# Negated maxima brought to the second score operand by 32x32 turns and small DMAs instead of TensorE transposes

### What is the reference?

```
B, LX, LY = (2, 512, 512);  E, H = (256, 16);  HD = 16;  FF = 1024   # sizes of origin; the inputs are (128, 128, 256)
h = _ln(x, ln1_g, ln1_b)
q = (h @ sa_wq + sa_bq).reshape(Bx, Lx, H, HD) * scale      # k and v alike; rope on q and k
a = _attn(q, k, v, causal=True).reshape(Bx, Lx, E)          # softmax(q k^T) v for each head
x = x + (a @ sa_wo + sa_bo)
...  # the same with q from _ln(x, ln2), k and v from the context y, not causal
h = _ln(x, ln3_g, ln3_b)
x = x + (gelu(h @ fc1_w + fc1_b) @ fc2_w + fc2_b)
# second layer: hidden_states = x, target_hidden_states = context
scores = jnp.einsum('bsd,btd->bst', hidden_states, target)
ti = jnp.einsum('bst,btd->bsd', softmax(scores), target)
out = jnp.tanh(jnp.concatenate([hidden_states, ti], -1) @ trans_W + trans_b) + hidden_states
```

### Which lines change?

The maxima no longer go into the queries. DVE writes them to a small tile of its own, `z` (128 partitions x 4 groups x 32 columns, of which 4 are used and the others are zero), and turns it in 32x32 blocks into `zt` (`zt_s`, `zt_c`). After this turn the 4 rows of maxima that belong to a block of 32 queries lie on the first 4 partitions of that block. SP copies them from there into the rows MX of `qtm` (partitions 19, 51, 83, 115) with four DMAs, one for each block (`max_rows`). `qtm` itself is now a second eviction by ACT of the first turn of the queries, and it has two buffers. PE's steps `trqm_s` and `trqm_c` are gone; `p2s` and `p2c` wait for the DMAs.

All else is the same work, in another order. The steps have other places and lags: PE has 28 steps a slot, `p2s` and `pv_s` run one slot later than before (u - 2), so do `pv_c`, `y_c`, `trx3`, `kvc`, `trkc`, `trq_c`, `p1c`, `trk_s`, `trq_s`, `f2a` and others; `p2c` stays at u - 3, `fy` at u - 7. The banks are dealt out anew: `qk`, `f1a`, `kvc`, `vcw`, `trf` now use A1; `trq_s`, `trkc`, `fy`, `y_c` use A0; `pv_s`, `pv_c`, `y_s`, `trx2`, `trx3`, `trfa` use B0. `sc` is used in the order p2s, p1c, p1s, p2c. Waits that others imply are left out, and `f2` starts its sums with the other half of the chunks. The scratch for DMA descriptors is set to 8192 bytes.

```diff
-        qtm = {c: sb(f"qtm_{c}", [P, G, P]) for c in "sc"}
+        qtm = {c: ring(f"qtm_{c}", [P, G, P], 2) for c in "sc"}
+        z, zt = [{c: sb(f"{name}_{c}", [P, G, 32]) for c in "sc"} for name in ("z", "zt")]
+        zd_s, zd_c = [[sem(f"zd_{c}{i}") for i in range(2)] for c in "sc"]
 # SP
+            def max_rows(c, t, landed):
+                for i in range(G):
+                    sp.dma_start(qtm[c][t % 2][MX:P:32, :, 32 * i:32 * i + 32],
+                                 zt[c][32 * i:32 * i + G, :, :]).then_inc(landed[t % 2], 16)
+            def zd_c_(t):
+                if live(t):
+                    need(sp, s["zt_c"], done(t))
+                    max_rows("c", t, zd_c)
 # PE
-            def trqm_s(at):
-                if live(at):
-                    after(at, (("tqk", 1, 2),), (("ghib", 1, -3),))
-                    transposes(A0, qz["s"].rearrange("p h e -> p (h e)"), G).then_inc(s["trqm_s"], 1)
-            def trqm_c(at):
...
+            def p2s_(t):
+                if live(t):
+                    need(pe, zd_s[t % 2], 64 * (t // 2 + 1))
+                    need(pe, s["exp_c"], 4 * done(t - 2))
+                    heads(kt["s"][t % NB["kt_s"]], qtm["s"][t % 2], 2 * HD, False)
+                    diagonal_mask(mask_t_bf).then_inc(s["p2s"], 1)
 # DVE
             def maxima(c, signal):
                 for h in range(2):
-                    out = qz[c].rearrange("p (g r) e -> p r g e", r=G)[:, 2 * h:2 * h + 2, :, MX]
+                    out = z[c][:, :, 0:G].rearrange("p g r -> p r g")[:, 2 * h:2 * h + 2, :]
+            def turned(c, signal):
+                dve.transpose(zt[c][:, :, :].rearrange("p g a -> p (g a)"),
+                              z[c][:, :, :].rearrange("p g b -> p (g b)")).then_inc(signal, 1)
 # ACT
+            def qtm_s_(t):
+                if live(t):
+                    copy(qtm["s"][t % 2][:, :, :], per_k(A0, 2 * E), s["qtm_s"])
 # the lists of every engine, as PE's:
-                p1s((i, u - 1))
-                trqm_c((i, u - 3))
...
+                p2s_(u - 2)
+                pv_c_(u - 4)
...
```

More of the change, by code:

```diff
@@ L224, in build, with live, live_pair, steps @@
         N_CST = 16 * (1 + 8 + 5 + 6 + 1 + 10)
[L226 to L237, removed]
+        def live(t):
+            return 0 <= t < TILES
+        def live_pair(t):
+            return 1 <= t <= TILES
+        def steps(slot, extra):
+            for u in range(TILES + extra):
+                slot(u)
         block = ctx.enter_context(nc.Block())
@@ L290, in load_c @@
[L290 to L305, removed]
@@ L315, in _ @@
+            steps(slot, 9)
             for q in st_o:
@@ L351, in _ @@
             pe.wait_ge(st_setup, 1)
[L353 to L361, removed]
             def transposes(out, src, count):
@@ L602, in trkc @@
-            def trkc(at):
-                if live(at):
-                    pe.wait_ge(s["addkc"], n(at))
-                    transposes(A1, kcz[:, :, :].rearrange("p h e -> p (h e)"), G).then_inc(s["trkc"], 1)
-            def slot(i, u):
-                p1s((i, u - 1))
-                trqm_c((i, u - 3))
-                f1a((i, u - 4))
-                qk((i, u))
-                trfa((i, u - 7))
-                p2c((i, u - 3))
-                vcw((i, u - 3))
-                fy0((i, u - 7))
-                fy((i, u - 7))
-                f2a((i, u - 4))
-                trqm_s((i, u - 1))
-                pv_c((i, u - 3))
-                trq_s((i, u))
-                p2s((i, u - 1))
-                kvc((i, u - 2))
-                y_c((i, u - 3))
-                pv_s((i, u - 1))
-                trkc((i, u - 2))
-                trq_c((i, u - 2))
-                f2b((i, u - 4))
-                trk_s((i, u))
-                y_s((i, u - 1))
-                trx3((i, u - 3))
-                trf((i, u - 6))
-                trx2((i, u - 1))
-                p1c((i, u - 2))
-                fs((i, u - 6))
-                vs((i, u))
-                f1b((i, u - 3))
-                qc((i, u - 1))
@@ L642, in _ @@
+            steps(slot, 7)
         @block.vector
@@ L1135, in _, with fatt_t_, ftan_ @@
-            steps(act, slot)
+            def fatt_t_(t):
+                if live(t):
+                    need(act, s["trfa"], done(t))
+                    copy(fatt_t[:, :], B0[:, 0:P], s["fatt_t"])
+            def ftan_(t):
+                if live(t):
+                    need(act, s["fy"], done(t))
+                    if t >= TILES - 4:
+                        need(act, s["fout"], done(t - 1))
+                    act.activation(fpre[:, :], A0[:, 0:E], ACT.Tanh).then_inc(s["ftan"], 1)
@@ L1138, in _ @@
+            steps(slot, 8)
         @block.gpsimd
```

1119 lines of the change are left out of this document (590 added, 529 removed).

### What does the profiler show before the change?

The page is one execution under the profiler, slowest core; times in us unless marked ns, Lnnn a source line. Parts: engine busy times, 40 slices in busy tenths (PEclk is TensorE's granted clock), DMA queues, the critical chain, the costliest instruction groups (busy, mean ns, idle before and its releaser), DMA issues.

```text
span 3375.6 us, 98793 instructions
## 1 busy us (share of the span) xinstructions
PE 3233.6 (96%) x40908; PEld 2750.2 (81%) x40908; DVE 2440.5 (72%) x5068; ACT 2211.2 (66%) x4737; POOL 1447.4 (43%) x2180
## 2 busy tenths in 40 slices
PE   3799999999999999999999999999999999999997
PEld 2588888888888888888888888888888888888886
DVE  3577777777777777777777777777777777777773
ACT  0367667666666666676676676666666766766764
POOL 0344444444444444444444444444444444444431
PEclk7799999999999999999999999999999999999998
DMA  3000000000000000000000000000000000000000
GB/s 89 20 16 21 27 20 21 27 20 22 25 21 26 21 21 27 21 21 27 20 21 27 21 21 27 20 25 22 21 27 21 21 27 21 20 27 21 21 13 10
DMA packets 83132, 79.62 MB, mean 24 GB/s; under 512 B 11904, under 2 KB 82432, under 8 KB 82688
## 3 DMA queue, kind: packets, MB, share of 16 engines
q1 hardware_dynamic: 82688, 73.30, 7.3%
HBM read 56.49 MB, written 16.78 MB: 22 GB/s over the span
## 4 chain that ended last, share of the span: by engine, by line
PE 86%; DVE 5%; POOL 4%; issue 3%; SPq 0%; ACT 0%; DMA 0%; DVEq 0%; POOLq 0%; ACTq 0%
PE sc L396 13%; PE A L365 12%; PE B L370 8%; PE B L372 6%; PE B L371 6%; PE B L444 4%; POOL kcf L1144 4%; PE C L370 3%; PE A L370 3%; PE C L371 3%; PE A L371 3%; PE C L372 3%; PE A L372 3%; PE A L455 3%; PE A L583 3%; PE B L365 3%
## 5 line engine op out<-in xcount | busy, mean ns | idle before, releaser
L1144 POOL TENSOR_TENSOR kcf<-tkc,rope_c 128x256 f32<-128x256 f32 x128 | 125.0, 976 | 671.5 <-DVE tkc L737 671.5
L750 DVE TENSOR_REDUCE qkz<-sc 128x8 f32<-128x1024 f32 x256 | 301.7, 1220 | 51.0 <-PE sc L386 51.0
L1008 ACT ACTIVATE pt_s<-sc 128x512 f32<-128x512 f32 x512 | 264.4, 602 | 105.2 <-PE sc L386 105.2
L750 DVE TENSOR_REDUCE qcz<-sc 128x8 f32<-128x1024 f32 x256 | 300.4, 1216 | 0.0
L1008 ACT ACTIVATE pt_c<-sc 128x512 f32<-128x512 f32 x512 | 264.5, 604 | 7.4 <-PE sc L396 5.9
L1149 POOL TENSOR_TENSOR rstd<-bmv,eps_t 128x1 f32<-128x1 f32 x384 | 84.0, 219 | 429.8 <-DVE bmv L720 429.8
L1144 POOL TENSOR_TENSOR qkf<-tqk,rope_c 128x512 f32<-128x512 f32 x128 | 211.6, 1653 | 121.2 <-DVE tqk L734 121.2
L365 PE MATMUL A<-ident,qkz 128*128 128x128 f32 x1536 | 240.8, 280 | 15.2 <-DVE qkz L794 7.9
L1151 POOL TENSOR_TENSOR rstd<-rstd,mhalf 128x1 f32<-128x1 f32 x384 | 234.4, 610 | 30.1
L974 ACT COPY kt_c<-A 128x512 f32<-128x512 f32 x128 | 75.1, 587 | 245.5 <-PE A L365 245.5
L1144 POOL TENSOR_TENSOR qcf<-tqc,rope_c 128x256 f32<-128x256 f32 x128 | 93.3, 729 | 324.7 <-DVE tqc L734 324.7
(11 more groups left out here) (230 smaller groups left out, 11532.7 us busy)
## 6 DMA issues: line engine op xcount, KB each, us to landing
rows_in<-in_x SPq DMA_DIRECT2D x128, 128.0 KB, 2.2
xt_f<-in_x_t SPq DMA_DIRECT2D x128, 128.0 KB, 2.2
rows_in<-in_ctx_t SPq DMA_DIRECT2D x128, 128.0 KB, 2.3
out<-o_out SPq DMA_DIRECT2D x128, 128.0 KB, 1.7
pt_s<-in_L_xattn_fc_w SPq DMA_DIRECT2D x1, 1024.0 KB, 5.0
rows_in<-in_L_xattn_fc_w SPq DMA_DIRECT2D x1, 1024.0 KB, 5.4
w_out_s<-in_L_xattn_sa_wo SPq DMA_DIRECT2D x4, 64.0 KB, 5.5
w_out_c<-in_L_xattn_ca_wo SPq DMA_DIRECT2D x4, 64.0 KB, 4.2
```

The source lines that it names most:

```text
L750: dve.tensor_reduce(out, sc[:, 2 * h:2 * h + 2, :].rearrange("p r (g k) -> p r g k", g=G), AX_X, ALU.max, negate=True).then_inc(signal, 1)
L1008: act.activation(pt[c][:, r, :, :].rearrange("p g q -> p (g q)"), sc[:, r, :], ACT.Exp).then_inc(signal, 1)
L1144: pool.tensor_tensor(out[:, :].rearrange("p (h e) -> p h e", e=HD), t[:, :].rearrange("p (h e) -> p h e", e=HD), rope_c[:, :].unsqueeze(1) ...
```

### What were the times without the change?

| | |
|---|---|
| median of 3 runs | 3378.58 us |
| the profiled execution | 3377.42 us |
| its span, first to last instruction | 3375.6 us |
| PE busy | 3233.6 us, 96% |
| PE weight loads | 2750.2 us, 81% |
| DVE busy | 2440.5 us, 72% |
| ACT busy | 2211.2 us, 66% |
| POOL busy | 1447.4 us, 43% |
| data moved by DMA | 79.62 MB, mean 24 GB/s |

### What did the forecast say?

TensorE (PE), busy 96% of the span, was taken as the bound. Slot 25.14 - 0.95 - 0.24 + 0.1 = 24.05 us, times 128 = 3078, plus 163 for fill and drain, plus about 3: 3245 us, range 3213 to 3300.

### Faster or slower?

The edit saved 5.0% of the run time.

The changed kernel takes 3210.5 us, the median of 4 runs (3207.8 to 3211.6), against 3378.1 us of the kernel before on the same chip: a ratio of 0.950, with a 95% interval of 0.949 to 0.952. The kernel is faster by 168 us.

What follows compares the result with a forecast made beforehand.

Steps and rivals of the forecast that it cites:

- Fill and drain: Span outside the 128 slots: 158 us today, forecast 163 because the DMA path is bare at either end.
- The turns: On PE, the cross turn (0.42 us) and self turn (0.53 us) go: together 0.95 us a slot, 122 us.
- The wait for the keys: PE's wait for DVE's sum of the rotated keys, 0.24 us a slot, counted as gone: 31 us.
- the four tight places: PE steps trkc, f1b, qk, pv_c with slack at or under 0.2 us: 0.1 us added, slot 24.05 us.
- I take each at its distance in the old order: The remaining 28 PE steps only change places and keep their old start-to-start distances; bounded at 0.2 us either way.
- The DMA path: Cross maxima to p2c by four small DMAs: 6.8 us, covered by 7.3 us of PE work, slack 0.5.
- Rival 1: Slow DMA landing makes p2c wait; at 5.5 us landing, 3600 us. Chance 6% slower, 3% about level.
- Rival 2: Slack too thin: evictions and DVE's row miss places; slot 24.4 to 24.8, 3290 to 3340 us; chance 12%.
- Rival 3: PE gives back whole turn durations, 8 x 280 ns = 2.24 us a slot; about 3085 us; chance 1%.

Runs made afterwards that it cites:

- trkc early: The changed kernel with PE's turn of the cross keys, trkc, moved ahead of f2a instead of behind it; 3341.8 us.
- mechanism alone: The kernel before, its order, lags and banks kept, with only the maxima path by z, 32x32 turn and small DMAs, and qtm as second eviction; 3281.8 us, ratio 0.972.
- Eight turns more: The changed kernel with eight more 128x128 transposes of the identity a tile on PE, directly ahead of fy0; 3308.0 us.
- ot_s first: The changed kernel with DVE's turn ot_s moved ahead of rotkc in its list; 3171.2 us, ratio 0.939 to the kernel before.
- before, trq_c first: The kernel before with two PE neighbours exchanged, trq_c now ahead of trkc; 3343.2 us.
- fy0 late: The changed kernel with PE's step fy0 moved behind vcw, directly ahead of fy, in all tiles; 3318.9 us.
- DMAs twice: The changed kernel with every four small DMAs preceded by four into a spare tile, PE waiting for all eight; 3379.2 us, ratio 1.0005 to the kernel before.
- fy0 late in the last five: The changed kernel with fy0 moved directly ahead of fy for tiles 123 to 127 alone; 3216.1 us.

### Why was the prediction right, and where it failed?

The step that failed is "Fill and drain: 158 today; [...] so 163": it measured 141.1, 22 of the 34 us between forecast and result. The slot came out within 0.09 us, in part by luck: the turns were put too high by 0.13 to 0.15 us and the gain of the new order too low by 0.24, and the two work against each other.

- **The turns** ("together 0.95 us a slot"): 0.805 taken out of the old order, 0.822 put into the new. The distances behind four turns held their neighbour's start-up as well. The size was 16 to 18% too large, up to 19 us too much.
- **The wait for the keys** ("I count the 0.24 us a slot as gone") and **the four tight places** ("24.05"): net I had 0.14 us a slot for the new order, 18 us; it gave 0.376, 48 us. That the wait goes, and that f2a covers it, was right (trkc early). I compared the mean distances between starts of the mechanism alone and of the changed kernel, step by step. `pv_s`, behind which the turn of the keys waited, takes 1.31 and 1.01 us: 0.30 for the wait that I had at 0.24. All other steps together give another 0.07, where I had put 0.1 on top. That small sum hides larger pieces: the turns of `x` and `xhat` take 0.45 less and `f2` 0.18 less, `fy` 0.28 more, `trq_s` and `trk_s` together 0.23 more, `p1c` 0.13 more. So "I take each at its distance in the old order" held for the sum and not for the steps. Part of this were waits that PE's own rows do not show: the weight loads of before wait 65.5 us for `kcz` and 34.4 for `qkz` (PE's rows: 31.1 and 7.9), and the new order put 0.34, 0.19 and 0.19 us a slot in their place, which the tight places stood for; I had named `f1b` and `qk` rightly, but `trq_c` behind `ot_s`, the largest, not at all.
- **Which row counts.** The table has the change of the slot, of all waits of the weight loads and of all waits of the matmuls, us a slot, the waits added over the stretch from 600 to 2900 us (the rows `issue` too). In the five runs that move one step or lengthen one path the slot goes with the loads' waits to within 0.12 us; the matmuls' own waits miss 0.14 to 0.5 us in four. It does not hold beyond that. Eight turns more is work added, and the waits stay. And from the mechanism alone to the changed kernel, where many steps moved, the loads' waits fell by 0.10 us and the slot by 0.38: neither sum of waits explains the new order, and what a step costs behind its new neighbour I can only read from the starts. The Trainium skill (Perfetto Trace Analysis, Identifying the Most-Contended Engine) says that the matmuls' busy share is no good measure of how close TensorE is to its limit, because they are pipelined; the traces agree: 23.77 of 23.96 us busy, and 0.29 more could be had.

| | slot | loads' waits | matmuls' waits |
|---|---|---|---|
| ot_s first | -0.29 | -0.33 | 0.00 |
| before, trq_c first | -0.27 | -0.31 | -0.23 |
| trkc early | +1.06 | +1.07 | +0.84 |
| fy0 late | +0.83 | +0.72 | +0.33 |
| DMAs twice | +1.21 | +1.17 | +1.07 |
| eight turns more | +0.82 | -0.05 | 0.00 |
| mechanism alone to changed kernel | -0.38 | -0.10 | -0.24 |

- **Fill and drain** ("of which I count half, so 163"): this is the step with the largest miss, 22 us. The mechanism's share was right (5.8 against 5; in the new order, with and without DMAs, 10.0). What I left out is that the new order works in the fill and the drain too. There the lists are half empty, and a slot lasts as long as its chain across engines (the chain of the last tiles goes through PE, ACT and DVE in turn). 5 us of the 22 are the place of `fy0` (fy0 late in the last five). From the mechanism alone to the changed kernel the first p1s comes 1.8 us earlier, the fill is 7.6 and the tail 15.6 us shorter (less 3.0, the eight slots' share in the shorter slot, this is 22). So the order does it, with the banks dealt out anew: `fy0`, which no longer waits for `fatt_t`, is worth about 1 us in a tile of the end. Which steps give the rest of the other 17 us is open. TensorE's granted clock helped too: over the last 60 us it was 0.90, 0.84 and 0.83 in thirds before, and 1.00, 0.91 and 0.95 after (1.00 is 2.4 GHz; less is a stretch with part of its time at 1.2), with PE busier there (44.3 us against 40.8). With `fy0` late in the last tiles it was 0.91, 1.00 and 0.91. In the whole I can't part this from the shorter chain.
- **The DMA path** (slack 0.5): covered, with 1.0 us. Issue was slower than taken (0.57 for 0.49), landing faster (1.59 us from the start of the last issue, for the 2.2 taken). DVE's turn took 0.30 us for the 0.32 taken. Rival 1 did not come, though only 2.3 us of path away: DMAs twice ends level with the kernel before.
- **Rival 2** (slot 24.4 to 24.8) did not come, though its mechanism is there in small: the waits for `ot_s`, `tqc` and `qtm_s`, of which the first cost 0.29 us a slot.
- **Rival 3** (8 x 280 ns) fell with eight turns more. The Trainium skill (DMA: Bandwidth & Descriptors, Rules for kernel authors) says that transfers under 64 KB pay mostly overhead. These have 2 KB each and take 3.3 us in fours; it was no obstacle, because the time lies beside PE's work.

Sum: 128 x (1.181 - 1.09) = 12 us and 22 us from the constant part make the 34 us between 3245 and 3210.5.

### What carries over to other kernels?

On a TensorE that is busy throughout, read the waits of the weight loads beside those of the matmuls: a regular one can be won even where the matmul rows have no gap (`ot_s`, 39 us). Its row is an upper bound and not the price: the wait for `kcz` had 0.51 us a slot and gave 0.27, since another wait grew. Judge by the sum of all rows after the edit, and for a reordering of many steps by the distances between starts. For a change that reorders lists, work out fill and drain apart from the steady slot, as chains across engines; the gain there does not follow from the slot. Look there for a step that waits only because it shares a bank. A step of PE that nobody waits for belongs in front of one that waits: `fy0` and `f2a` each cover about a microsecond.

### What did the runs show of the hardware?

A 128x128 float32 turn on PE, in a row of eight, costs its queue 0.103 us net at full clock (0.116 from start to start, and 0.10 us less at the step behind the eight) though the record of a turn lasts 272 to 287 ns. Four copies within SBUF, each 4 partitions by 4 runs of 128 bytes, take 0.53 to 0.57 us each to issue on SP; the last landed 1.6 us after its issue began. In the steady slot they cost the others nothing: with its eight copies and without them it differs by 0.005 us.
